# Token rows scattered per expert in the gate stage, loaded 256 at a time, in a two-block transformer kernel on one core

## The edit

The separate dispatch stage is gone. The gate stage works in four groups of 16 tiles. In each, after the logits, VectorE makes the one-hot masks, TensorE sums them into each token's slot within its expert (`psS`), and GpSimd scatters every tile's rows twice, once for each of its two experts, to per-expert regions of a larger `expert_tab`: 128 indirect DMAs, at most four in flight. A row is one word longer and carries its token number. SyncE writes 256 pad rows behind each expert's region. The expert stage has 72 steps of 256 rows. SyncE loads them with a plain DMA, up to six steps ahead; ScalarE copies the expert's up and gate matrices; TensorE takes those as the stationary operand with 256 token columns moving, which gives h already turned; the down product takes six matmuls; VectorE applies the weight on the way out; GpSimd issues two scatters with add per step, from three buffers for y.

```diff
@@ gate: GpSimd
-            for b in range(nb // 2):
...
-                pool.tensor_tensor(scaled[:], x_all[:, one_seq, :], wide(acc_a), ALU.mult).then_inc(s_mul, 1)
-                pool.wait_ge(s_mul, b + 1)
-                pool.tensor_tensor(x_all[:, one_seq, :], scaled[:], wide(acc_b), ALU.add).then_inc(s_base[0], 1)
+            def powers(g):
+                pool.wait_ge(s_var, g + 1)
+                pool.tensor_tensor(rr[:, g], vv[:, g], mhalf[:, g], ALU.pow).then_inc(s_p, 1)
+
+            def scatter(g):
+                pool.wait_ge(s_idx, g + 1)
+                for t in range(GT):
+                    for k in range(2):
+                        n = 2 * (GT * g + t) + k
+                        if n >= FLIGHT:
+                            pool.wait_ge(s_tab[n % FLIGHT], 16 * (n // FLIGHT))
+                        pool.indirect_dma_start(ytab, bass.IndirectOffsetOnAxis(ap=idx[:, g, k, t:t + 1], axis=0),
+                                                rows[:, GT * g + t, :], None).then_inc(s_tab[n % FLIGHT], 16)
+            powers(0)
+            for g in range(NG):
+                if g + 1 < NG:
+                    powers(g + 1)
+                scatter(g)
+            for n in range(FLIGHT):
+                pool.wait_ge(s_tab[n], 16 * 2 * nt // FLIGHT)
@@ gate: VectorE, TensorE
+            for g in range(NG):
+                if g + 1 < NG:
+                    measure(g + 1)
+                route(g)
+                if g + 1 < NG:
+                    make(g + 1)
...
+                pe.matmul(flat(psS[:]), tri[:], flat(mask[:, g]), start=True, stop=False, skip_group_check=True)
+                for j in range(1, GT):
+                    k = pe.matmul(flat(psS[:, j:GT]), ones[:], flat(mask[:, g, 0:GT - j]), start=False, stop=(g == 0 and j == GT - 1),
+                                  skip_group_check=True)
@@ gate: SyncE
-            sp.dma_start(ytab[0:nt * P].rearrange("(p t) c -> p t c", p=P), rows[:]).then_inc(s_out, 16)
+            sp.wait_ge(s_pad, 1)
+            for e in range(E):
+                row = sp.value_load(padrow[0:1, e:e + 1], min_val=0, max_val=E * CAP - PAIR)
+                sp.dma_start(ytab[bass.ds(row, PAIR)].rearrange("(p k) c -> p k c", k=2), pad[:]).then_inc(s_out, 16)
+            sp.wait_ge(s_out, 16 * (3 + NG + E))
@@ experts: SyncE loads in place of GpSimd's gather
+                if not isinstance(s, int) or s >= NBUF:
+                    sp.wait_ge(s_sc[k % 3], scattered(s - NBUF, k) + 32)
+                row = sp.value_load(rowb[0:1, bass.ds(s, 1)], min_val=0, max_val=E * CAP)
+                sp.dma_start(xg[k][:], ytab[bass.ds(row, PAIR)].rearrange("(p k) c -> p k c", k=2)).then_inc(s_ld[k], 16)
@@ experts: TensorE
-                    pe.matmul(psU[n][:, 0:DE], xT[n][:], flat(w1s[:, e, :]), start=True, stop=True).then_inc(s_g2, 1)
-                    pe.matmul(psG[n][:, 0:DE], xT[n][:], flat(w2s[:, e, :]), start=True, stop=True).then_inc(s_g, 1)
+                    for f in range(2):
+                        i = pe.matmul(psU[n][:, f], ws[n][:, 0, P * f:P * f + P], xT[n][:], start=True, stop=True)
+                    i.then_inc(s_u, 1)
+                    for f in range(2):
+                        i = pe.matmul(psG[n][:, f], ws[n][:, 1, P * f:P * f + P], xT[n][:], start=True, stop=True)
+                    i.then_inc(s_g, 1)
+                    pe.matmul(psR[n][0:FC[2], 0], ws[n][:, 0, 2 * P:DE], xT[n][:], start=True, stop=True)
+                    pe.matmul(psR[n][0:FC[2], 1], ws[n][:, 1, 2 * P:DE], xT[n][:], start=True, stop=True).then_inc(s_r, 1)
...
+                    for a in range(2):
+                        for f, wd in enumerate(FC):
+                            i = pe.matmul(psY[:, m, a], h[m][0:wd, f, P * a:P * a + P], flat(w3s[0:wd, f, e, :]), start=(f == 0),
+                                          stop=(f == len(FC) - 1))
@@ experts: GpSimd
-                if s + GATH < ntl:
-                    gather(s + GATH)
-                if s:
-                    scatter(s - 1)
+            for t in range(NPAIR):
+                m = t % 3
+                pool.wait_ge(s_yc, t + 1)
+                if t >= 3:
+                    pool.wait_ge(s_sc[m], 32 * (t // 3))
+                for a in range(2):
+                    at = xg[t % NBUF][:, a, C + E:YP].bitcast(I32)
+                    pool.indirect_dma_start(out, bass.IndirectOffsetOnAxis(ap=at, axis=0), y[m][:, a], None, compute_op=ALU.add)\
+                        .then_inc(s_sc[m], 16)
```

More of the change, by code:

```diff
@@ L53 @@
 FC = [128, 128, 96]
-YP = C + E
+YP = C + E + 1
 def rec_rows(of, parts=8):
@@ L1635, in ahead_loads, with gate @@
     loads += [(a["w3s"][0:w, f], W3T[P * f:P * f + w]) for f, w in enumerate(FC)]
     return a, loads
-def gate(nc, x_all, ident, ahead, mask, rows, zeros, ytab, s_out, out, nb):
+NG = 4
+FLIGHT = 4
+GT = NB * TT // NG
+def gate(nc, x_all, ident, ahead, emap, rowb, lim, ytab, out, nb):
     nt = nb * TT
     with ExitStack() as ctx:
-        sb = lambda name, shape, dt: ctx.enter_context(nc.sbuf_tensor("gt_" + name, shape, dt))
+        sb = lambda name, shape, dt=F32: ctx.enter_context(nc.sbuf_tensor("gt_" + name, shape, dt))
@@ L1660, in gate @@
[L1660 to L1664, removed]
+        gws, rmsw, iotae, w12, tri, ones, iota, slotb, ids, pad, turns = (ahead[n] for n in (
+            "gate_w", "rms_w", "iotae", "w12", "tri", "ones", "iota", "slotb", "ids", "pad", "turns"))
@@ new lines, in gate @@
+        rows = sb("table_rows", [P, nt, YP])
+        zeros = sb("zeros", [P, C])
+        stats = sb("stats", [P, nt, 6])
+        a_, b_, mean, minus, var, acc_a, acc_b = (sb(n, [P, nt]) for n in (
+            "a", "b", "mean", "minus_mean", "var", "acc_a", "acc_b"))
+        vv, rr, mhalf = (sb(n, [P, NG, 2, GT]) for n in ("variances", "roots", "mhalf"))
+        warm = sb("warm", [P, 1])
+        yT = [sb(f"yT{i}", [P, T]) for i in range(2)]
+        lgs, pen, slotf = (sb(n, [P, GT, E]) for n in ("lgs", "pen", "slotf"))
@@ new lines, in gate @@
+        oh, prod = (sb(n, [P, 2, GT, E]) for n in ("oh", "prod"))
+        top, wab, sums = (sb(n, [P, 2, GT]) for n in ("top", "wab", "sums"))
+        low, d, ex = (sb(n, [P, GT]) for n in ("low", "d", "ex"))
+        mask = sb("mask", [P, NG, GT, E], BF16)
+        msum = sb("msum", [P, NG, E], BF16)
+        part = sb("part", [P, E])
+        idx = sb("idx", [P, NG, 2, GT], I32)
+        cnt, cnt2, tiles, last, onesf = (sb(n, [P, E]) for n in ("cnt", "cnt2", "tiles", "last", "onesf"))
+        padrow = sb("padrow", [P, E], I32)
@@ new lines, in gate @@
+        full = sb("full", [P, E, NPAIR])
+        cmp, prodt = sb("cmp", [P, NPAIR, E]), sb("prodt", [P, NPAIR, E])
+        ef, rel, e7, firsts, empty, rowf = (sb(n, [P, NPAIR]) for n in ("ef", "rel", "e7", "firsts", "empty", "rowf"))
+        limf = sb("limf", [P, 2, NPAIR])
+        psX = [ctx.enter_context(nc.psum_tensor(f"gt_psX{i}", [P, T], F32)) for i in range(2)]
+        psL = [ctx.enter_context(nc.psum_tensor(f"gt_psL{i}", [P, GT, E], F32)) for i in range(2)]
+        psS = ctx.enter_context(nc.psum_tensor("gt_psS", [P, GT, E], F32))
@@ new lines, in gate @@
+        psN = ctx.enter_context(nc.psum_tensor("gt_psN", [P, E], F32))
+        s_set, s_c, s_var, s_p, s_y, s_tr, s_yT, s_lr, s_d, s_ex, s_mask, s_slot, s_idx, s_acc, s_base, s_scaled, s_rd, \
+            s_cnt, s_pad, s_out = (sem(n) for n in (
+                "set", "chain", "variances", "powers", "y_ready", "turned", "yT_ready", "logits_ready", "difference", "exp_ready",
+                "masks", "slots", "index_ready", "factors", "base_ready", "matrices_scaled", "logits_read",
+                "counts", "pad_rows", "output_written"))
@@ L1665, in gate @@
+        s_tab = [sem(f"table_written{n}") for n in range(FLIGHT)]
         block = ctx.enter_context(nc.Block())
@@ L1685, in _ @@
             pool.memset(zeros[:], 0.0).then_inc(s_set, 1)
-            pool.memset(one[:], 1.0).then_inc(s_set, 1)
+            pool.tensor_copy(rows[:, :, C + E].bitcast(I32), ids[:]).then_inc(s_set, 1)
             pool.wait_ge(s_set, 3)
[L1688 to L1697, removed]
-            for b in range(nb // 2):
[L1699 to L1702, removed]
-                pool.tensor_tensor(scaled[:], x_all[:, one_seq, :], wide(acc_a), ALU.mult).then_inc(s_mul, 1)
-                pool.wait_ge(s_mul, b + 1)
-                pool.tensor_tensor(x_all[:, one_seq, :], scaled[:], wide(acc_b), ALU.add).then_inc(s_base[0], 1)
+            def powers(g):
[17 more added lines that the diff above has]
+                pool.wait_ge(s_tab[n], 16 * 2 * nt // FLIGHT)
         @block.vector
@@ L1714, in link, with measure @@
                 dve.wait_ge(s_c, chain[0])
[L1716 to L1719, removed]
+            def measure(g):
+                part_ = slice(GT * g, GT * g + GT)
+                for t in range(GT * g, GT * g + GT):
                     i = dve.bn_stats(stats[:, t], x_all[:, t])
                 link(i)
```

(227 more changed lines are left out.)

370 lines of the change are left out of this document (93 added, 277 removed).

## The program it belongs to

```python
x = _layernorm(x)
y = _rmsnorm(x, rms_w)
logits = jnp.einsum('bsd,ed->bse', y, gate_w)                 # E = 8
vals, idx = jax.lax.top_k(logits, 2)
w = jax.nn.softmax(vals, axis=-1)
w_full = jnp.einsum('bsk,bske->bse', w, one_hot(idx, E))
up = jnp.einsum('bsd,end->bsen', y, W1)                       # 128 -> 352
gate = jnp.einsum('bsd,end->bsen', y, W2)
out = jnp.einsum('bsen,emn->bsem', silu(up) * gate, W3)       # 352 -> 128
return x + jnp.einsum('bsem,bse->bsm', out, w_full)
```

## The kernel as it stood

| what | value |
|---|---|
| median of 3 runs | 1656.59 us |
| profiled execution (among 1653.88 to 1662.22 us), its span | 1655.3 us |
| gate stage, first instruction | 1089.65 us from the start |
| first gather of the expert stage | 1194.24 us |
| expert stage's gathers (L2053) | 136, mean 985 ns, 133.9 us busy |
| expert stage's scatters with add (L2062) | 136, mean 1605 ns, 218.3 us busy |
| chain that ended last, from 1200 us on | issue 53.3%, gathers 26.6%, scatters 9.7% |
| 1300 to 1600 us: mean busy of PE, DVE, ACT, POOL | 91%, 64%, 45%, 78% |

### Profiler output for the unedited kernel

One profiled execution on the slowest core, in us unless ns is written; L12 is line 12 of the kernel. 1 busy time (PEld: TensorE's weight loads), 2 busy tenths in 40 slices (PEclk: granted clock), 3 DMA queues, 4 the chain that ended last, 5 costly groups with the idle time before them and its releaser, 6 DMA issues. The chain is left out here.

```text
span 1655.3 us, 35150 instructions
## 1 busy us (share of the span) xinstructions
PE 1193.6 (72%) x9544; PEld 716.0 (43%) x9547; DVE 1149.6 (69%) x3227; ACT 834.3 (50%) x2033; POOL 939.0 (57%) x991
## 2 busy tenths in 40 slices
PE   1788887888688888574045376637099889889997
PEld 1333333433334333473035244427065556556655
DVE  2888887888678877386742588866866666666664
ACT  1577776777667777111212367634144444444443
POOL 1455565665465552341035378765267777777777
PEclk7899999999999999665558678755599999999999
DMA  4533333443224331461024201300423233333333
GB/s 102 160 88 85 95 90 91 106 99 100 79 76 105 92 85 58 145 220 61 0 79 85 69 29 32 118 7 25 189 35 42 40 43 41 41 41 41 40 42 38
DMA packets 87045, 124.62 MB, mean 75 GB/s; under 512 B 22050, under 2 KB 57826, under 8 KB 82834
## 3 DMA queue, kind: packets, MB, share of 16 engines
q0 software_dynamic: 39712, 44.13, 16.8%
q1 hardware_dynamic: 39170, 65.92, 12.2%
q10 hardware_dynamic: 8032, 12.93, 2.2%
HBM read 65.23 MB, written 57.16 MB: 74 GB/s over the span
## 5 line engine op out<-in xcount | busy, mean ns | idle before, releaser
L551 DVE TENSOR_REDUCE mx<-psS 128x2 f32<-128x768 f32 (+3 forms) x384 | 387.3, 1040 | 119.1 <-PE psS L442 117.9
L622 ACT ACTIVATE probs<-psE 128x512 f32<-128x512 f32 (+2 forms) x768 | 352.1, 524 | 127.8 <-PE psE L456 124.4
L344 POOL TENSOR_SCALAR_AFFINE_SELECT probs<-probs 128x512 f32<-128x512 f32 x256 | 161.5, 641 | 250.9 <-ACT probs L622 250.6
L2062 POOL DMA_INDIRECT out<-ex_y,ex_idx x136 | 218.3, 1605 | 60.7 <-issue 34.1
L456 PE MATMUL psE<-qop,kop 63*128 63x512 bf16 (+3 forms) x1024 | 185.3, 306 | 53.4 <-ACT probs L622 28.3
L468 PE MATMUL psY<-probs,vaug 128*32 128x512 f32 (+3 forms) x2048 | 167.8, 446 | 9.2 <-POOL probs L344 9.2
L2053 POOL DMA_INDIRECT ex_xg<-expert_tab,ex_idx x136 | 133.9, 985 | 60.9 <-issue 38.4
L2120 PE MATMUL ex_psY<-ah_w3s,ex_hT 128*128 (+1 forms) x816 | 127.9, 294 | 25.9 <-DVE ex_y L2046 23.4
L442 PE MATMUL psS<-kop,qop 61*128 61x128 bf16 (+3 forms) x1024 | 140.1, 306 | 0.0
L2130 ACT ACTIVATE ex_hT<-ex_psH 128x256 f32<-128x256 f32 x136 | 52.1, 383 | 157.8 <-PE ex_psH L2096 154.9
L437 PE MATMUL psS<-maskq,spread 64*128 64x128 bf16 (+2 forms) x1536 | 114.6, 225 | 16.9 <-DVE mx L551 16.6
(11 more groups left out here) (330 smaller groups left out, 2491.0 us busy)
## 6 DMA issues: line engine op xcount, KB each, us to landing
y_scr<-ysb SPq DMA_DIRECT2D x64, 256.0 KB, 2.6
qkv_scr<-parts SPq DMA_DIRECT2D x32, 384.0 KB, 2.6
qop<-qkv_scr POOLq DMA_DIRECT2D x30, 192.0 KB, 4.8
kop<-qkv_scr POOLq DMA_DIRECT2D x30, 192.0 KB, 6.4
expert_tab<-table_rows SPq DMA_DIRECT2D x1, 4352.0 KB, 13.5
pj_num<-y_scr SPq DMA_DIRECT2D x16, 256.0 KB
pj_rec<-rec_scr SPq DMA_DIRECT2D x16, 256.0 KB
x_scr<-x_all ACTq DMA_DIRECT2D x16, 256.0 KB, 3.4
```

Source lines behind the costliest of these rows:

```text
L344: pool.affine_select(diag, diag, [[0, HG], [1, P]], ALU.is_ge, 0.0, base=0, channel_multiplier=-1).then_inc(s_msk, 1)
L551: dve.tensor_reduce(out, src, AX, ALU.max).then_inc(s_su, 1)
L622: act.activation(probs[st % 2][j][:, 2 * p + h0:2 * p + h0 + nh, :].rearrange("p h q -> p (h q)"), ring_bank(st, k)[:, 0:nh * W[j]], ACT.E ...
L2062: pool.indirect_dma_start(out, bass.IndirectOffsetOnAxis(ap=idx[t % 8][:], axis=0), y[m][:], None, compute_op=ALU.add).then_inc(s_sc[m], 16)
```

## Forecast, written ahead of the run

Before, GpSimd's issuing was taken as the bound; after, TensorE in the expert stage. Expert stage start at 1301 us plus 329 us (306 for 72 steps, 23 allowance) made 1630 us, 27 us less; range 1598 to 1708 us.

## On the chip

Run time went up by 2.6%.

The changed kernel takes 1701.47 us (median of 4 runs, 1699.02 to 1704.64), beside 1658.5 us for the kernel before (median of 4): ratio 1.026, 95% interval 1.0234 to 1.0286. It is slower by about 43 us, where 27 us less was forecast. The profiled execution took 1699.02 us, its span is 1696.5 us.

A forecast was written before the change was run, and what follows sets the result against it.

The forecast's parts named there:

- What bounds the kernel before: Expert stage before: GpSimd's issuing sets the pace, 3.23 us a tile, about 440 us for 136 tiles, TensorE close behind.
- The gate stage's price: Gate stage: 128 scatters on GpSimd at 1.29 us, 165 us in all; expert stage starts at 1301, 107 us later.
- The way to the slower side that the forecast named: Gate stage: scatters without add take 1.94 us each, 83 us more, 1713 us; slower by over 0.5% had chance 0.24.
- TensorE's work in a step: Expert stage: up and gate, down products and transposes take TensorE about 4.25 us per 256 rows, 306 us for 72 steps.
- TensorE becomes the limit: Expert stage: with gathers off GpSimd (3.9 us a step left), TensorE's about 4.25 us a step sets the pace.
- The allowance of 23 us: Expert stage: 23 us added to 306 for filling, draining, cold clock and experts' first steps, making about 329 us.

## Afterwards

### Why the prediction was wrong

The forecast was 1630 us between 1598 and 1708, with a chance of 64% on faster; the kernel took 1701 us, inside the range but on the other side. The main cause of the slowdown is a serial loop in the expert stage that the forecast did not have. In each step of 256 rows VectorE first wrote y (the step's weighted output), then the last third of the next step's h (silu(up) times gate); TensorE's down product of 1.6 us waited for that, and only behind its end did VectorE load three numbers from SBUF into registers, 2.45 us with hand-overs, before it could write the next y. The step took 5.24 us. With nothing changed but the place of these three loads, ahead of the wait for the product, the step took 4.18 us and the kernel 1637.0 us, 1.1% faster than the kernel before (ratio 0.985 to 0.993) and 64 us faster than the change as made.

Point by point:

- What bounds the kernel before: GpSimd's alternation of gather and scatter, 3.23 us a tile. In the trace before, the scatters follow each other at 3.18 us in the median and 3.28 in the mean, and the expert stage took 461 us. This held.
- The gate stage's price: 128 scatters at 1.29 us each, first one at 1121 us, expert stage from 1301 us. Measured 1.265 us each, 1115 and 1292.6 us. Held; of the 8 us that it was too high, 4 are the gate stage's own start, at 1085.6 instead of 1089.7 us. Scattering a group of 32 a second time made the kernel 45 us slower in its one run, so the issue of scatters does set this stage's length.
- The way to the slower side that the forecast named: that a scatter without add would take as long as one with it, 1.6 us. It did not happen: 0.968 us without add against 1.554 us with add, both for 128 scattered rows. The kernel became slower by another route, though the time of 1713 us that this route would have given is close to the measured one; the nearness is chance. (The stated range ended at 1708, below that route's own time.)
- TensorE's work in a step, 4.25 us (its terms, 2.6 for up and gate, 1.4 for the down product and 0.3 for two transposes, add up to 4.3). As a size it held: up, gate and rest follow each other at 0.43 us per 256 columns, and with the loads moved the step is 4.18 us and TensorE is busy 96% of the time.
- "TensorE becomes the limit": this is the step that failed. I added up each engine's work and took the largest, and did not follow the order of VectorE's program from one step into the next. The three loads were missing altogether. Two y buffers in place of three, which needs one load less, took 0.75 us off the step though y then has less room; so one load, with its address arithmetic and its wait, is worth 0.75 us. Doing h's last third ahead of y took 0.28 us off. The size of the miss is what moving the loads gave back: 1.06 us in the common step (5.24 - 4.18), 67 us over the sum of the steps, 68 us from the gate stage's start to the end (610.9 to 542.9 us). Without the loop the change brings 565.6 - 542.9 = 23 us between these traces (19 between the medians, 1656.35 and 1637.01), where 27 were forecast.
- The allowance of 23 us for filling, draining, a cold clock and the first steps of experts. It was too small. With the three loads moved, the expert stage takes 335.7 us from its first load; 72 steps of 4.18 us are 301 of them, which leaves 35. As the change was made, 15.4 us pass from the first load to the first y (the granted clock was 0.50 until 1300 us, 0.89 in the next 10) and 6.4 us from the start of the last y to the end. 14 of the 71 steps took 6 us or more, and 13 with the loads moved. They wait for scatters to land: as the change was made, 13 of the 14 start y 0.14 to 0.15 us behind the landing. A long step is 1 us longer than a common one as the change was made, so their part in the miss is small; with the loads moved it is 2.2 us longer.

The rival explanation was that y waits for the scatters before it to land, to which the profile puts 205 of the 275 us of VectorE's idle time before y. But every such wait was still there when the loads moved, and the step fell by 1.06 us; with two buffers for y in place of three, where y has to wait for later landings, it fell by 0.75. The semaphores in the changed kernel's trace agree: in the 57 common steps y starts 0.6 to 1.65 us before the scatters of the step before have landed. Landings hold 13 of the 14 long steps, and none of the common ones.

The Trainium skill (DMA: Bandwidth & Descriptors, "Latency and other measured facts") gives a floor of about 600 ns for a tensor_load. The trace names the three loads TENSOR_LOAD, and the figure stands between two measurements here: the instruction's own record lasts 0.30 to 0.35 us (medians of the scatter counts and of the expert's number), and taking a load out shortens the step by 0.75 us. That it is this kind of load that the figure is for, no run here shows. The Trainium skill also says (Perfetto Trace Analysis, "DMA Instruction — SWDGE (GPSIMD)") that the profiler's end of a DMA issued by GpSimd is the end of writing its descriptors and not of moving the data. The trace agrees: a gather of the kernel before is 0.99 us of GpSimd and lands 2.6 us after its issue.

### What to carry to other kernels

When work is moved so that another engine should become the limit, follow one engine's program across two steps and look for a loop that passes through two engines; the largest busy time per step is only a lower bound. Put loads of registers ahead of a wait that they do not depend on: three of them behind it cost this kernel 64 us. Before a wait is put down to a landing, compare the landing's time with the start of what is said to wait for it. A wait for several semaphores is labelled with one of them in the profile; where the chain of waits shows pieces of the sequencer in that gap, as it did here, the time went there.

### What the runs showed of the hardware

- An indirect DMA of 128 rows costs GpSimd 0.97 us without add, in either direction (gather 0.985 us, scatter 0.968 us), and 1.55 us with add (1.61 in the kernel before), and 0.30 us lie between two. So scattered rows cost as much as gathered ones, and the 0.6 us on top go with the add; the plain scatters and those with add write different tensors, and no run changes the add alone.
- A scatter with add of 128 rows lands 3.3 us after its issue (median), a plain one 2.3 us, a gather 2.6 us.
- Loading one number from SBUF into a VectorE register, with the arithmetic and the wait that go with it, costs about 0.75 us of VectorE's time in order, none of which is counted as busy. In the last steps, written out behind the loop with fixed addresses, it costs 0.65 us (a step of 4.8 us with three loads, 4.15 with two).
